# Two-layer cross-attention and mixture of experts on one core: SyncE's loads two sequences ahead, and another order of work within a half of layer 1

**Trace summary.** How to read it: one execution, slowest core, us unless ns; L and a number is a source line. 1 busy time by engine, 2 the same in 40 slices (tenths; PEclk the granted TensorE clock), 3 DMA queues, 4 the chain that set the end, 5 groups by cost and what they waited for, 6 DMA issues and landing times.

```text
span 2509.5 us, 52799 instructions
## 1 busy us (share of the span) xinstructions
PE 2046.0 (82%) x16352; PEld 1602.9 (64%) x16353; DVE 1506.5 (60%) x4591; ACT 1070.6 (43%) x2276; POOL 1110.6 (44%) x1595
## 2 busy tenths in 40 slices
PE   4999999999965999999938889898888849997000
PEld 3777777777754777787826666666666638786000
DVE  3677777777762444444436878888877624443333
ACT  2555555555532333333325555555555513332000
POOL 1455555555556000000065777777776341000766
PEclk9999999999987999999969999999999969999555
DMA  5222222222226444444443333333333144444555
GB/s 202 62 75 79 77 78 80 81 80 72 81 85 148 151 146 150 150 149 149 147 158 117 100 98 104 106 104 102 97 97 96 48 93 150 150 149 134 173 177 168
DMA packets 206441, 292.77 MB, mean 117 GB/s; under 512 B 34229, under 2 KB 155319, under 8 KB 205879
## 3 DMA queue, kind: packets, MB, share of 16 engines
q1 hardware_dynamic: 164199, 185.12, 23.0%
q0 software_dynamic: 37584, 102.81, 13.2%
q10 hardware_dynamic: 4608, 4.20, 1.2%
HBM read 155.69 MB, written 136.33 MB: 116 GB/s over the span
## 4 chain that ended last, share of the span: by engine, by line
PE 50%; DVE 18%; issue 9%; DMA 8%; POOL 7%; ACT 4%; SPq 3%; DVEq 0%; POOLq 0%; ACTq 0%
PE ps L1434 16%; PE ps L1442 7%; DVE mx L927 6%; PE ps L1447 4%; DMA mrow<-mrowd 3%; DVE XL L892 3%; PE ps L1286 3%; POOL xsort L558 3%; PE ps L1370 3%; PE ps L1379 3%; PE ps L1308 3%; POOL ygath L614 3%; PE ps L1320 2%; PE ps L1453 2%; ACT W L762 2%
## 5 line engine op out<-in xcount | busy, mean ns | idle before, releaser
L1434 PE MATMUL ps<-wgu,ygath 128*128 x1664 | 441.3, 388 | 27.9 <-issue 23.0
L558 POOL DMA_INDIRECT xsort<-xn,xidx x384 | 385.0, 1003 | 134.9 <-issue 132.7
L614 POOL DMA_INDIRECT ygath<-ysort,yidx x384 | 373.5, 973 | 152.1 <-issue 94.5
L1174 DVE TENSOR_TENSOR ygath<-ygath,ps 128x128 f32<-128x128 f32 x416 | 119.6, 288 | 442.2 <-ACT ygath L841 442.2
L927 DVE TENSOR_REDUCE mx<-ps 128x16 f32<-128x1920 f32 x128 | 275.2, 2150 | 156.4 <-PE ps L1286 156.1
L1434 PEld LDWEIGHTS ps<-wgu,ygath 128*128 128x128 f32 x1664 | 285.3, 191 | 74.4 <-issue 52.3
L606 POOL CAST yidx<-rows_of 128x8 uint32 (+1 forms) x64 | 12.4, 194 | 685.2 <-SPq L297 680.1
L845 ACT ACTIVATE ygath<-ps 128x256 f32<-128x256 f32 x416 | 159.4, 383 | 231.3 <-PE ps L1447 231.2
L1370 PE MATMUL ps<-W,wsgu 128*128 128x256 f32 x1024 | 252.8, 391 | 0.8 <-ACT th L781 0.8
L1442 PE MATMUL ps<-wd,ygath 128*128 x832 | 248.1, 380 | 2.8 <-DVE ygath L1186 2.8
L841 ACT ACTIVATE ygath<-ps 128x128 f32<-128x128 f32 x416 | 115.3, 277 | 302.2 <-PE ps L1434 302.2
(11 more groups left out here) (174 smaller groups left out, 3880.0 us busy)
## 6 DMA issues: line engine op xcount, KB each, us to landing
ygath<-xsort SPq DMA_DIRECT2D x416, 128.0 KB, 2.1
ysort<-ygath SPq DMA_DIRECT2D x208, 256.0 KB, 2.3
based<-XO SPq DMA_DIRECT2D x64, 256.0 KB, 2.1
XB<-in_x SPq DMA_DIRECT2D x32, 256.0 KB
wgu<-in_wgu SPq DMA_DIRECT2D x2, 4096.0 KB, 14.2
XB<-based SPq DMA_DIRECT2D x32, 256.0 KB
X<-based SPq DMA_DIRECT2D x32, 256.0 KB
out_x<-X SPq DMA_DIRECT2D x32, 256.0 KB, 2.2
```

What stands on the lines that cost most here:

```text
L558: e.indirect_dma_start(out=xsort, in_=xn2[s][:, t, :], in_offset=None, out_offset=bass.IndirectOffsetOnAxis(ap=xidx[s][:, t * 4 + k:t * 4 ...
L614: e.indirect_dma_start(out=ygath[s][:, t * 4 + k, :], out_offset=None, in_=ysort, in_offset=bass.IndirectOffsetOnAxis(ap=yidx[s][:, t * 4 ...
L1434: mm = e.matmul(ps[:, 2 + h, 0:2 * F], xtT[h][:, c, :], wgu[:, bass.ds(x * (DC * 2 * F) + c * 2 * F, 2 * F)], start=(c == 0), stop=(c == D ...
```

**Old kernel.**

| what | value |
|---|---|
| device time, median of 3 runs | 2508.7 us (2508.01 to 2512.95) |
| profiled execution, its device time | 2511.34 us |
| its span, first to last instruction | 2509.5 us |
| mean granted TensorE clock | 0.929 of full speed |
| busy over the span: PE, DVE, ACT, POOL | 82%, 60%, 43%, 44% |
| instructions | 52799 |

**Reference program.**

```python
x = x + L0_xattn(_layernorm(x), ctx, ctx, ...)            # 16 heads of 16, no mask, output weight Wo
x = x + L0_ffn(_layernorm(x), ...)    # 16 experts, 4 of them per token, out of 2 of 4 groups; and a shared expert
x = x + L1_xattn(_layernorm(x), ctx, mask, ...)           # 16 heads of 16, masked context, biases
x = x + L1_ffn(_layernorm(x), ...)    # 16 experts, 2 of them per token; and a shared expert
```

**Change tried.** SyncE's lists get `load:m` for `load:n`: in half h it issues the load of sequence h+2 ahead of the store of h-2, where it issued the load of h+1 there. In the order of SyncE's queue the load of h+2 so stands ahead of the store of h-2, where it stood behind it. To begin with, `load_first` issues the loads of sequences 0 and 1. In layer 1 the lists of the four other engines are put in another order, and some stages get another letter, so that they are worked on a half earlier or later:

- TensorE: `KV`, `Q` and `S0` of the next sequence (n) now stand in the half before its own, `PV` at the end of its own half and not early in the next, `T2` one half earlier (b for c).
- ScalarE: `KB`, `V`, `Q` and `xnT1` of the next sequence, `exp1` in its own half, `xn2` one half earlier.
- VectorE: `out` right behind `max0`, `base` last.
- GpSimd: `rstd1` first in its own half (it was last in the half before: the same place in the queue), `xb` behind it, of h-1 and not of h.

No computation is added or left out.

```diff
-    "SP0": "load:n store:c",
-    "PE1": "Q:a PV:b T2:c S0:a G:c S1:a OX:b U:c MT:a ST0:a SH:c T1:n ST1:a rank:c KV:n",
-    "ACT1": "xnT1:a exp1:b KB:a xn2:c V:a Q:a xnT2:c OT:b th:c TH:c xn1:n MTs:a exp0:a",
-    "DVE1": "ln1:n max0:a nm:c max1:a split:a HS:c out:b choose:c base:c weigh:c x1:b place:c",
-    "Pool1": "gather:m xb:a rstd2:c scatter:d rstd1:n",
-    "SP1": "load:n store:c",
+    "SP0": "load:m store:c",
+    "PE1": "OX:b G:c S1:a KV:n U:c MT:a T1:n ST0:a SH:c rank:c ST1:a Q:n PV:a S0:n T2:b",
+    "ACT1": "OT:b xnT2:c xn1:n th:c V:n TH:c MTs:a KB:n exp0:a xnT1:n exp1:a Q:n xn2:b",
+    "DVE1": "ln1:n max0:a out:b nm:c max1:a split:a HS:c choose:c x1:b weigh:c place:c base:c",
+    "Pool1": "rstd1:a xb:b gather:m rstd2:c scatter:d",
+    "SP1": "load:m store:c",
...
             def load_first(L):
                 load(L, 0, 0)
+                load(L, 0, 1)
```

**Effect.** The kernel now needs 1.1% less time.

The changed kernel takes 2486.9 us (median of 4 runs, 2482.17 to 2487.88), the kernel before 2510.8 us on the same chip (4 runs, 2508.01 to 2516.01). The ratio is 0.9894, with a 95% interval from 0.9871 to 0.9916. It is 1.1% faster, and within the range of the prediction; but the span of the profiled execution fell by 23.5 us, from 2509.5 to 2486.0, where the prediction's terms had 31.9.

What follows compares the result with a forecast made beforehand. Layer 0 was taken as bound by TensorE, layer 1 by GpSimd right behind the store-load loop. Terms +0.9 - 9.0 - 11.8 - 8 - 4 = -31.9 us from 2511.3 gave 2479.4; median 2.6 lower: 2477, range 2459 to 2496.

Steps and rivals of the forecast that it cites:

- Layer 0: Layer 0's attention: load ahead of store ends most of TensorE's PV wait for the exponentials; gain 9.0 us, at most 10.7.
- in layer 0 the change doesn't do what it says: Rival, chance 0.08: xb comes late by GpSimd's own loop, layer 0 gains nothing, layer 1 all; 2486 us.
- First halves: Layer 1's first halves: GpSimd's wait for X before xb goes; gain 8 us, at least 0, at most 15.6.
- Steady halves: Layer 1, 25 halves: VectorE's load wait goes, GpSimd binds, 21.96 to 21.49 us each; gain 11.8, at most 16.
- the attention's loop: Layer 1's scores, maxima, exponentials, PV, next scores: taken as 20 to 20.5 us in the new order, below 21.49.
- I keep 21.49: Layer 1: GpSimd's time per half, the mean over eleven old halves, kept for the new order although xb moves.
- Last halves: Layer 1's end: OX of sequence 31 comes sooner and out no longer behind HS; gain some 4 us, bounds 0 and 8.
- The gain at OX: Layer 1's end: OX first in its half, waiting only about 1 us for one copy; gain 4.6 - 1 us.
- Start and what lies between: Kernel start: two more DMAs ahead of the weights cost 0.9 us; the stretches between were forecast unchanged.
- Another wait takes the load's place: Rival, chance 0.17: ScalarE held by rstd1, or GpSimd waiting for VectorE; layer 1's steady and first halves stay, 2496 to 2497 us.
- GpSimd's indirect DMAs stretch: Rival, chance 0.06: layer 1's twelve indirect DMAs per half lengthen beside a busier VectorE; half 23.8 us, total 2535 us.

Runs made afterwards that it cites:

- r_sp0: Kernel before with layer 0's load two ahead and ahead of the store, both first loads ahead of the weights, layer 1 as before; 2499.9 us, ratio 0.9968.
- r_sp01: Kernel before with both SyncE lists and first loads of the changed kernel, the four other engines' lists old; 2490.1 us, ratio 0.9934.
- r_lists: Changed kernel with SyncE's lists and first loads as before, so only layer 1's new lists of the other engines; 2565.3 us, ratio 1.0221.
- r_thin: Changed kernel with layer 1's eight multiply-adds of ln1 cut from 256 to 16 columns; 2472.6 us, ratio to the kernel before 0.9852.
- r_xb_back: Changed kernel with xb behind the gathers again, in its own half; 2479.7 us, ratio to the kernel before 0.9861.
- r_cast: Changed kernel with the cast of the gather's indices as its own stage ahead of xb; 2465.4 us, ratio to the kernel before 0.9800.

**Why the prediction was right and wrong.**

**Layer 0: right**, in mechanism and size: 9.0 forecast, 8.7 measured, alone in r_sp0 as in the whole. TensorE's wait for the exponentials fell from 9.7 to 2.3 us, a little more than the 1 us that was named. The time of the rival "in layer 0 the change doesn't do what it says", 2486, is where the kernel landed; but its reason is refuted by the earlier trace rows and their counterparts. The agreement is chance.

**First halves: right**, 7.3 of 8. The waits of `xb` for X (8.0 us in the earlier trace rows) went. The loads alone brought 2.1 of it (r_sp01) and the lists alone nothing (r_lists, 147.25), so most of it takes both.

**Steady halves: the step that failed.** The bound was named rightly: GpSimd, with TensorE at 19.97 close to the 20 to 20.5 that the prediction took for the attention's loop. But "I keep 21.49" mis-sized the term: 11.8 forecast, 3.4 measured over 23 of the 25 halves. The prediction asked of the move of `xb` only what it does to the indirect DMAs. These kept their mean: 973 ns a gather before and 968 after, 1047 and 1067 a scatter. It did not ask which small operations come to lie beside `ln1`: those of `rstd2`, and the three grew by 0.49 us a half against the kernel before, shown by r_thin with 0.47. Without that the half is 21.36, and the term would have been 23 x (21.97 - 21.36) = 14.0.

The 21.49 itself was right for the old order: r_sp01, with the early loads alone, settles at 21.51. The new order does not keep it; there the half settles at 21.78, so the step that failed is that the new order of GpSimd's list was costed at nothing, where it took 0.27 us a half. Against r_sp01 (group means in 1380:1960) the three small operations are longer by 2 x (1429 - 1292) ns = 0.27 us a half, since in r_sp01 `rstd` is stretched too, to 816 ns; the scatters by 4 x (1067 - 1011) ns = 0.22, by the one beside `X`; and the 0.13 of idle time ahead of the cast is gone. That makes 0.36, of which shorter rows elsewhere in the list give back a part. r_thin tested the first of these; the price of the scatter is read from the traces alone. A reading was wrong too: of the 17.0 us that GpSimd waited before, five waits of 9.0 us in all stand behind `xb` and ahead of `rstd2` (timeline), and so were for `x1` and not for `ln1`.

**Last halves: right in sign, off in size**, 8.5 for 4, past the bound of 8. The gain at OX that was reckoned is there (4.6 to 1.1). For the rest r_sp01 has 109.18 from cast 31 to the last scatter, r_sp0, with layer 1 as before, 111.44, against 113.05; some 1.6 of the 8.5 may thus be the difference of single executions. Which wait gave the remainder was not separated.

**Start and what lies between**: +1.8 for +0.9, and +1.5 and +1.1 in stretches that the change does not touch; over the runs the stretch from PV 30 to layer 1's first gather goes from 572 to 578 us.

**The sum.** The steady term fell 8.4 us short, and the stretches that were to cost 0.9 in all cost 4.4; the last halves gave 4.5 more than forecast and so hid half of the steady miss.

**The rivals.** "Another wait takes the load's place": no, GpSimd waits for nobody in the steady halves. "GpSimd's indirect DMAs stretch": not in the mean, but single ones do, by 0.29 us for the last scatter of a half. The rule of the Trainium skill (SBUF — State Buffer, section "SBUF: two separate sides"), that a VectorE instruction with two SBUF operands and a GpSimd instruction that reads SBUF hold the shared port for a whole instruction each, agrees with the traces, at other instructions than the prediction looked at: `ve` waits out up to one multiply-add (0.24 to 0.51 us, one multiply-add being 0.48), and one multiply-add waits out `xb` (0.48 to 1.99). What the page adds, that GpSimd can't write descriptors meanwhile, it says of VectorE instructions in a 2-port mode; no run here tests it.

**What to carry to other kernels.**

When two loops are nearly as long, the second is the size of the gain: work out its list instruction by instruction, in the new order and with its new neighbours, not as the mean of the old one. A load queued behind a store inherits the wait of the store; the cure is free where the load's buffers are free earlier, and a new order of the other engines should be tried with it and without it, since alone it made this kernel 2% slower. An engine that is 45% busy over the kernel, and 75% in the stretch that it bounds, can be the bound; the distance of equal instructions, and gaps that end on "issue", show it.

**What the runs showed of the hardware.**

- Small GpSimd operations on 128x2 elements take 0.24, 0.22 and 0.72 us alone and 0.51, 0.44 and 0.93 beside VectorE's 128x256 multiply-adds from two SBUF operands; a 1.28 us GpSimd addition makes one such multiply-add 1.99 us long, up to 2.16 in the steady halves. In each pair one alone pays: the longest multiply-add of the changed kernel's steady halves is 0.55, and `xb` keeps its 1.27 to 1.29 in r_xb_back, where the multiply-add that pays begins 0.40 to 0.59 us before it and ends 0.29 to 0.30 behind it.
- An indirect DMA in a row costs GpSimd 0.95 us and a gap of 0.30. The first of a row costs 1.10 and a gap that depends on what stands ahead: 0.83 behind the 0.19 us cast that makes its indices, 0.65 behind another short operation, 0.17 behind one of 1.27. Behind the first of a row, none in the steady halves of the twelve traces takes over 0.98 us unless it overlaps a VectorE instruction with two SBUF operands (`X`, or a 256-column multiply-add of `ln1`); of those that do, some take more, up to 1.45.
- Runs spread more where layer 1's load stands behind the store. On one chip the kernel before spread over 20 us in 18 runs, r_sp0, with the old layer 1, over 16 in twelve, and r_lists over 20 in six; r_sp01, which differs from r_sp0 in layer 1's loads alone, spread over 3.5 in six. On another chip it was 13 in nine runs of the kernel before and 4 in five of r_cast. That a loop which holds the transfers of a store and a load varies so, and a list of issues does not, fits this; no run tried it by itself.
